# Causal mask of a softmax: from a TensorE product to VectorE's row-maximum operation

## The edit

The mask product goes. VectorE's maximum becomes one operation that adds the mask tile to the scores, multiplies the sum by -1, writes the result over the scores in PSUM and takes the row minimum of it (starting from `LARGEST`), which is the negated maximum. The exponential reads the negated row with a scale of -1. A tile `causal` of 1024 columns in bf16, of which each row takes the last w, is set up at the start.

```diff
--- before.py
+++ after.py
@@ -38,6 +38,7 @@
 SCALE = float(1.0 / np.sqrt(HD))
 EPS, EPS_RWKV = 1e-5, 1e-12
 BIG = 1e30
+LARGEST = 3e38
 THETA = 1000000.0
 ROUND = 12582912.0
 
@@ -302,6 +303,7 @@
         ident = square[:, 0, :]
         square16 = sb("square16", [P, 3, P], BF16)
         ones16 = sb("ones16", [P, P], BF16)
+        causal = sb("causal", [P, T], BF16)
         ones = sb("ones", [P, P])
         small = sb("small", [P, C_ALL])
         cols = sb("cols", [P, 2, 8])
@@ -761,7 +763,7 @@
                         act.wait_ge(S["max_ready"], n + 1)
                         act.activation(probs[:, i % 2, k, 0:w],
                                        ps[:, 2 * slot_n:2 * slot_n + 2, :].rearrange("p b n -> p (b n)")[:, 0:w], ACT.Exp,
-                                       bias=negmax[:, m:m + 1], accum_out=rowsum[:, r:r + 1]).then_inc(S["exp_done"], 1)
+                                       bias=negmax[:, m:m + 1], scale=-1.0, accum_out=rowsum[:, r:r + 1]).then_inc(S["exp_done"], 1)
                     if what == "high":
                         m = turns_before(i) + k
                         act.wait_ge(S["turn_done"], TURNS * gg + m + 1)
@@ -1002,6 +1004,7 @@
                     last.then_inc(S["xT_ready"], 1)
 
             dve.memset(ones[:], 1.0)
+            dve.memset(causal[:, 0:T - P], 0.0)
             link(dve.memset(ones16[:], 1.0))
 
             def attention(f):
@@ -1018,6 +1021,7 @@
                 if f == 0:
                     dve.wait_ge(S["square_in"], 16)
                     dve.tensor_copy(square16[:], square[:]).then_inc(S["consts_ready"], 1)
+                    link(dve.tensor_copy(causal[:, T - P:T], square[:, 1, :]))
                     dve.wait_ge(S["cols_in"], 16 * 8)
                 n_turn[0] += 1
                 for half in range(2):
@@ -1069,8 +1073,10 @@
                     if what == "max":
                         s, w, m = 2 * grp.slot(("scores", i, k)), (i % NT + 1) * P, (i % 2) * REP + k
                         dve.wait_ge(S["scores_ready"], softmax_n(gg, i, k) + 1)
-                        dve.tensor_reduce(negmax[:, m:m + 1], ps[:, s:s + 2, :].rearrange("p b n -> p (b n)")[:, 0:w],
-                                          AX.X, ALU.max, negate=True).then_inc(S["max_ready"], 1)
+                        row = ps[:, s:s + 2, :].rearrange("p b n -> p (b n)")[:, 0:w]
+                        dve.tensor_tensor_reduce(out=row, in0=row, in1=causal[:, T - w:T], scale=-1.0, scalar=LARGEST,
+                                                 op0=ALU.add, op1=ALU.min, accum_out=negmax[:, m:m + 1]
+                                                 ).then_inc(S["max_ready"], 1)
                     if what == "low":
                         m = turns_before(i) + k
                         dve.wait_ge(S["probsT_high"], TURNS * gg + m + 1)
@@ -1441,10 +1447,7 @@
                         for b in range(i // 4 + 1):
                             n1 = min(512, w - 512 * b)
                             last = products(ps[:, 2 * s + b, 0:n1], q, parts(keysT, slice(512 * b, 512 * b + n1)),
-                                            True, b < i // 4)
-
-                        last = pe.matmul(ps[:, 2 * s + i // 4, (i % 4) * P:(i % 4 + 1) * P], square16[:, 0, :], square16[:, 1, :],
-                                         start=False, stop=True)
+                                            True, True)
                         last.then_inc(S["scores_ready"], 1)
                     if what == "turn":
                         m = turns_before(i) + k
```

## The program it belongs to

```python
def attention(x, wq, wk, wv, wo):
    ...
    k = jnp.repeat(k, rep, axis=2)
    v = jnp.repeat(v, rep, axis=2)
    scores = jnp.einsum('bqhd,bkhd->bhqk', q, k) / np.sqrt(HD)
    causal = jnp.tril(jnp.ones((s, s), dtype=bool))
    scores = jnp.where(causal[None, None], scores, jnp.finfo(scores.dtype).min)
    probs = jax.nn.softmax(scores, axis=-1)
    out = jnp.einsum('bhqk,bkhd->bqhd', probs, v).reshape(b, s, H * HD)
    return out @ wo

x = x + 0.5 * _L0_ffn_ref(_layernorm(x, axis=-1), ...)    # attention, then experts
x = x + _L0_attn_ref(_layernorm(x, axis=-1), ...)         # recurrent layer
x = x + 0.5 * _L0_ffn_ref(_layernorm(x, axis=-1), ...)    # attention, then experts
```

## Where the time went without the edit

| | |
|---|---|
| time, median of 3 runs | 1351.36 us (1350.53 to 1351.88) |
| profiled execution: its own time, span | 1353.19 us, 1351.4 us |
| mean granted TensorE clock | 0.928 |
| busy: TensorE products | 1173.8 us (87%) |
| busy: VectorE, ScalarE, GpSimd | 956.3 us (71%), 771.2 us (57%), 598.9 us (44%) |
| row maxima (L1072), 256 of them | 191.4 us, mean 752 ns |
| exponentials (L762), 256 of them | 189.5 us, mean 741 ns |

### Its profile

How to read it: one execution, slowest core, us unless ns; L and a number is a source line. 1 busy time by engine, 2 the same in 40 slices (tenths; PEclk the granted TensorE clock), 3 DMA queues, 4 the chain that set the end, 5 groups by cost and what they waited for, 6 DMA issues and landing times.

```text
span 1351.4 us, 18618 instructions
## 1 busy us (share of the span) xinstructions
PE 1173.8 (87%) x6576; PEld 973.6 (72%) x6576; DVE 956.3 (71%) x1799; ACT 771.2 (57%) x1510; POOL 598.9 (44%) x450
## 2 busy tenths in 40 slices
PE   5799999999999399972388689999999999849994
PEld 4688888888787378851278578878878878638883
DVE  6677777777787757648757767777777788667773
ACT  5566566666564167742453666656566665427772
POOL 4664675675610034521412376566566460014541
PEclk9899999999999589995788899999999999859997
DMA  4100100100000941124100200010010000192113
GB/s 127 36 0 2 35 1 1 35 1 1 1 1 1 319 160 51 52 71 155 51 1 1 66 1 1 1 36 1 4 33 1 1 1 1 51 349 91 53 51 116
DMA packets 48651, 66.29 MB, mean 49 GB/s; under 512 B 5808, under 2 KB 34352, under 8 KB 48432
## 3 DMA queue, kind: packets, MB, share of 16 engines
q1 hardware_dynamic: 42032, 50.94, 11.6%
q0 software_dynamic: 4416, 12.06, 2.9%
q10 hardware_dynamic: 2112, 2.10, 0.4%
HBM read 54.86 MB, written 10.22 MB: 48 GB/s over the span
## 4 chain that ended last, share of the span: by engine, by line
PE 78%; DVE 10%; ACT 4%; DMA 2%; issue 2%; POOL 2%; SPq 0%; DVEq 0%; POOLq 0%; ACTq 0%
PE ps L1389 20%; PE ps L1391 19%; PE ps L1390 19%; PE ps L1458 9%; PE ps L1518 6%; PE ps L1506 2%; PE ps L1446 1%; DVE h L1093 1%; POOL probs L695 1%; DMA xs<-rows_dram,token_of 1%; PE ps L1526 1%; PE ps L1489 1%; PE ps L1361 1%; ACT probs L762 1%; DVE negmax L1072 1%
## 5 line engine op out<-in xcount | busy, mean ns | idle before, releaser
L762 ACT ACTIVATE probs<-ps,negmax 128x128 f32<-128x128 f32 (+7 forms) x256 | 189.5, 741 | 115.6 <-DVE negmax L1072 114.0
L768 ACT ACTIVATE probsT<-ps 128x512 fp32r<-128x512 f32 x288 | 171.1, 598 | 120.7 <-PE ps L1458 118.2
L1077 DVE TENSOR_TENSOR probsT<-ps,probsT 128x512 fp32r<-128x512 f32 x288 | 196.3, 685 | 54.0 <-ACT probsT L768 52.5
L1072 DVE TENSOR_REDUCE negmax<-ps 128x1 f32<-128x128 f32 (+7 forms) x256 | 191.4, 752 | 52.4 <-PE ps L1446 50.8
L619 POOL TENSOR_TENSOR crossed<-crossed,rope 128x512 f32<-128x512 f32 x70 | 91.1, 1301 | 232.5 <-ACT crossed L749 232.5
L1458 PE MATMUL ps<-square,probs 128*128 128x128 f32 x1152 | 170.6, 274 | 5.9 <-DVE values L1067 5.9
L666 POOL DMA_INDIRECT xs<-rows_dram,token_of x46 | 68.5, 1490 | 215.3 <-DVE token_of L1168 183.7
L1458 PEld LDWEIGHTS ps<-square,probs 128*128 128x128 f32 x1152 | 135.4, 141 | 29.6 <-DVE values L1067 6.2
L1093 DVE SCALAR_TENSOR_TENSOR h<-ps,rowinv,h 128x256 f32<-128x256 f32 x256 | 122.9, 481 | 46.6 <-PE ps L1391 34.5
L1389 PE MATMUL ps<-keysT,queriesT 128*128 128x512 f32 (+3 forms) x384 | 143.3, 373 | 12.7 <-ACT probs L762 6.7
L1176 DVE TENSOR_TENSOR parts<-experts,parts 128x1024 fp32r<-128x1024 f32 x92 | 112.2, 1225 | 49.8 <-ACT parts L808 49.2
(11 more groups left out here) (237 smaller groups left out, 2891.1 us busy)
## 6 DMA issues: line engine op xcount, KB each, us to landing
experts<-in_L_ffn_w_dram SPq DMA_DIRECT2D x48, 512.0 KB, 10.2
w_in<-in_L_ffn_wq_dram SPq DMA_DIRECT2D x8, 512.0 KB, 4.0
wo_in<-in_L_ffn_wo_dram SPq DMA_DIRECT2D x8, 512.0 KB, 5.7
rows_dram<-probs ACTq DMA_DIRECT2D x4, 512.0 KB, 10.1
probs<-y_dram SPq DMA_DIRECT2D x8, 256.0 KB, 4.5
mixT<-y_dram SPq DMA_DIRECT2D x8, 256.0 KB, 5.6
probs<-in_L_attn_x_dram SPq DMA_DIRECT2D x2, 512.0 KB, 4.7
w_in<-in_L_ffn_wk_dram SPq DMA_DIRECT2D x8, 128.0 KB, 4.8
```

The lines of the kernel that those rows point to most:

```text
L762: act.activation(probs[:, i % 2, k, 0:w], ps[:, 2 * slot_n:2 * slot_n + 2, :].rearrange("p b n -> p (b n)")[:, 0:w], ACT.Exp, bias=negmax[ ...
L768: act.activation(probsT[:, m % 3, 0, :], ps[:, 4 + m % 2, :], ACT.Copy).then_inc(S["probsT_high"], 1)
L1072: dve.tensor_reduce(negmax[:, m:m + 1], ps[:, s:s + 2, :].rearrange("p b n -> p (b n)")[:, 0:w], AX.X, ALU.max, negate=True).then_inc(S["m ...
L1077: dve.tensor_tensor(probsT[:, m % 3, 1, :], ps[:, 4 + m % 2, :], probsT[:, m % 3, 0, :].bitcast(F32), ALU.subtract).then_inc(S["probsT_low ...
```

## Expected

The prediction took TensorE to bound the two attention stages, with 93% of the chain of waits. It summed 1351.4 - 31 (mask products removed) + 7 (VectorE's longer operation) = 1327 us, range 1317 to 1346.

## Timing with the edit

New time over old: 0.9872, so faster.

The changed kernel takes 1333.97 us (median of 4 runs, 1333.47 to 1335.06) beside 1351.62 us for the kernel before: a ratio of 0.9872, 95% interval 0.9854 to 0.9889, or 17.7 us less. The profiled execution spans 1332.4 us.

What follows compares the result with a forecast made beforehand.

Steps and rivals of the forecast that it cites:

- TensorE bounds attention: Both attention stages: TensorE sets the time, busy 286.17 of 290 us and carrying 93% of the chain of waits.
- each mask product was worth 0.13 us: Attention stages, TensorE: 256 mask products removed at about 0.13 us each, 33 us, of which 31 us on the chain.
- the time would be given back by other waits: Follow-up without mask product: TensorE would wait longer for other engines afterwards, time within 2 us of 1334; no chance given.
- VectorE's operation would give back 7 us: Row maxima in attention: of 21 us added to VectorE, a third, 7 us, lands on the path.
- The price of the operation: VectorE's new row maximum: 692 ns at 512 columns from PSUM, beside 688 ns for the plain reduction.
- the 21 us of accumulator reads: VectorE in attention: 256 accumulator reads of 84 ns, 21 us, raising its share from 75% to about 85%.
- The removed term: TensorE in attention: the mask products' removal saves 31 us on the path.
- the added term: VectorE's row maximum in attention: later maxima and later subtractions that feed TensorE add 7 us to the path.
- The case in which it would have ended slower: Attention: writing masked scores into PSUM doubles VectorE's operation, maxima go from 172 to about 340 us, near 1420 us; slower 0.10.
- The constant tile's setup: Setting up the constant mask tile costs under 1 us.

## Looking back

### Why the prediction was right: the product's slot, in three sizes, and a VectorE operation that cost almost nothing

**The main cause.** The change saves 17.7 us (1351.62 to 1333.97) because the two attention stages are bound by TensorE and 256 mask products have left it. With the mask product left out and VectorE's old maximum kept, the kernel took 1330.35 us, 20.9 us less than before (interval of the ratio 0.9832 to 0.9865). With the mask product kept and VectorE's new operation put in, it took 1353.03 us, 1.8 us more (1.0002 to 1.0022). One part alone gives the gain, the other takes back a little, and the sum of both, 19.1 us less, is near what the change gave.

**That TensorE bounds attention: right.** It carried 93% of the chain of waits from 100 to 390 us before and carries 90% of it from 100 to 382 us after, at a granted clock of 1.00 in both. The stages shrank from 407.1 and 407.0 us to 397.8 and 398.1 us; the part outside them did not (537.3 and 536.5 us, the spans of 1351.4 and 1332.4 us less the stages).

**That each mask product was worth 0.13 us, 33 us for 256 and 31 us on the path: too large, the first of two steps that missed.** The spacing of starts was the right measure (the mask product's own record of 0.23 us is not), but the prediction read it at one place and took it for all. The rows that it read give 0.47 - 0.35 = 0.12 us and not 0.13, so 31 us in full and 29 us with its factor of 93%. In the changed kernel's trace the products around the 256 masks have come together by 23.1 us. Three kinds of places pay less than 0.12 us. The first: 82 masks are followed by a turn (four 128-column products) and not by a product with parts. In the kernel before, in TensorE's timeline:

```profile
248.29 0.28 PE L1391 MATMUL ps<-keysT,queriesT 128*128 128x256 f32 x1
...
248.41 0.10 PEld L1446 LDWEIGHTS ps<-square 128*128 128x128 bf16 x1
248.41 0.23 PE L1446 MATMUL ps<-square 128*128 128x128 bf16 x1
248.42 0.42 PEld L1458 LDWEIGHTS ps<-square,probs 128*128 128x128 f32 x4
248.48 0.61 PE L1458 MATMUL ps<-square,probs 128*128 128x128 f32 x4
...
248.81 0.19 PEld L1389 LDWEIGHTS ps<-keysT,queriesT 128*128 128x128 f32 x1
248.84 0.42 PE L1389 MATMUL ps<-keysT,queriesT 128*128 128x384 f32 x1
...
249.14 0.47 ACT L762 ACTIVATE probs<-ps,negmax 128x256 f32<-128x256 f32 x1 [0.61 <-DVE negmax L1072]
```

and the same place in the changed kernel:

```profile
242.93 0.28 PE L1397 MATMUL ps<-keysT,queriesT 128*128 128x256 f32 x1
...
243.05 0.60 PE L1461 MATMUL ps<-square,probs 128*128 128x128 f32 x4
...
243.41 0.42 PE L1395 MATMUL ps<-keysT,queriesT 128*128 128x384 f32 x1
...
243.78 0.47 ACT L764 ACTIVATE probs<-ps,negmax 128x256 f32<-128x256 f32 x1 [0.49 <-DVE negmax L1077]
```

From 248.29 to 248.84 are 0.55 us, from 242.93 to 243.41 are 0.48: 0.07 us saved, not 0.12, and 0.07 is also the median of the 82 (0.055 to 0.08 by the width of the row's last score product).

The second: 40 masks stand behind a last score product of only 128 columns and in front of a product with parts. Their median is 0.075 us. The other 134, behind 256 columns or more, give 0.12 us (0.115 to 0.14 by width and by what follows). An estimate from the three medians, 134 x 0.12 + 40 x 0.075 + 82 x 0.07, is 25 us.

The third: at 27 of the 256 places nothing came back. At 26 of them the changed kernel's TensorE waits for ScalarE or VectorE. Before, where a projection needs the PSUM slot that an exponential still reads (timeline; in brackets the idle time and its releaser):

```profile
249.27 0.34 PE L1391 MATMUL ps<-keysT,queriesT 128*128 128x384 f32 x1
249.45 0.10 PEld L1446 LDWEIGHTS ps<-square 128*128 128x128 bf16 x1 [0.16 <-issue]
249.45 0.23 PE L1446 MATMUL ps<-square 128*128 128x128 bf16 x1
249.51 0.19 ACT L762 ACTIVATION_READ_ACCUMULATOR probs<-ps,negmax 128x1 f32 x1
...
249.75 0.19 PEld L1389 LDWEIGHTS ps<-tokT,w_qkv 128*128 128x128 f32 x1 [0.21 <-ACT probs L762]
```

The same place in the changed kernel:

```profile
243.84 0.34 PE L1397 MATMUL ps<-keysT,queriesT 128*128 128x384 f32 x1
244.15 0.19 ACT L764 ACTIVATION_READ_ACCUMULATOR probs<-ps,negmax 128x1 f32 x1
...
244.39 0.19 PEld L1395 LDWEIGHTS ps<-tokT,w_qkv 128*128 128x128 f32 x1 [0.54 <-ACT probs L764]
```

From the last score product to the projection's weight load it was 0.48 us and is 0.55. TensorE's weight port comes 0.54 us early instead of having a mask to load, and waits for the same exponential. The chain share had hinted at a smaller price: the mask's 2.3% of 290 us over 96 masks is 0.07 us each, which for 256 is 18 us. That reading is too small for the term, as 23.1 us came back around the masks; it comes near the 17.7 us of the whole change by chance.

**That the time would be given back by other waits: not in the sum, and part of it was.** Within the stages, away from the masks, the intervals grew by 3.7 us with the mask product left out and the old maximum kept, and by 5.0 us in the changed kernel. Of the 5.0 us, 2.6 stand at eight places (0.17 to 0.47 us each) where TensorE's weight load waits for an exponential in both kernels, and longer now. One of them, before and in the changed kernel:

```profile
272.96 0.19 PEld L1389 LDWEIGHTS ps<-keysT,queriesT 128*128 128x128 f32 x1 [0.45 <-ACT probs L762]
```

```profile
267.34 0.19 PEld L1395 LDWEIGHTS ps<-keysT,queriesT 128*128 128x128 f32 x1 [0.78 <-ACT probs L764]
```

A TensorE that comes earlier waits longer for an exponential that did not become as much earlier.

**That VectorE's operation would give back 7 us: too large, the second step that missed.** The price of the operation was read well from the recurrent stage's operation with accumulator: 692 ns there, 700 ns here at 512 columns, against 688 ns for the reduction. The Trainium skill, "VectorE: DVE Perf Modes", section on the TRN2 errata, gives (N+151)/0.96 for an fp32 `tensor_tensor` add, an estimate of 691 ns at 512; the trace agrees with it within 2%. Wrong was the 21 us of accumulator reads as occupation of VectorE. They are recorded at 142 ns each, 36 us for 256, yet VectorE's busy time rose by 8.3 us only, since a read starts while its operation's record still runs (0.08 us before its end, by the median), and the next operation need not wait until the read's record ends. VectorE's timeline in the changed kernel:

```profile
241.05 0.42 DVE L1077 CUSTOM_DVE_ANT_0 ps<-ps,causal 128x256 f32<-128x256 f32 x1
...
241.39 0.14 DVE L1077 DVE_READ_ACCUMULATOR2_ANT negmax<- 128x1 f32 x1
...
241.56 0.47 ACT L764 ACTIVATE probs<-ps,negmax 128x256 f32<-128x256 f32 x1 [0.38 <-DVE negmax L1077]
```

With another operation ready behind it, the next one starts as soon after a 512-column maximum as before: 0.61 us in both kernels, by the medians. What grows is the way to the exponential, 241.05 to 241.56 here: at 512 columns it starts at the earliest 0.78 us after the maximum's start instead of 0.71, at 256 columns 0.52 instead of 0.46 by the medians. These 0.07 us count only where TensorE waits for an exponential, as at the projection above, and there they meet a mask product that no longer stands ahead of the maximum: from the last score product's start to the exponential's start it is 0.85 us before (248.29 to 249.14) and 0.85 after (242.93 to 243.78). By the medians at 256 columns it is 0.85 us in both, 0.78 with the mask product left out and the old maximum kept, and 0.92 with the mask product kept and the new operation put in. So the two changes cancel on this way, and at a wait for an exponential the changed kernel is no earlier than the kernel before.

**How the sum came near.** It was 31 - 7 = 24 us, and 17.7 were measured. The removed term was 8 us too high (31, against 23), the waits elsewhere in the stages were missing from it (3.7 us with the mask product alone left out), and the added term was more than 5 us too high (7, against 1.5 within the stages and 1.8 for the whole kernel with the mask product kept). The mistakes offset each other in part. With the sizes measured within the stages the sum is 23.4 (around the masks, with the mask product alone left out) - 3.7 - 1.5 = 18.2 us, which is what the stages of the changed kernel gave. That the time of 1333.97 us lies inside the range of 1317 to 1346, 7 us above the predicted 1327, is in part luck of this kind.

**The case in which it would have ended slower.** That VectorE would come to bound the stage, near 1420 us, did not happen: the write into PSUM added 12 ns to the 688. The prediction put the maxima at 172 us there, doubled to 340, but the page before has 191.4 us, which doubled are 383. VectorE's share would rise from 75% to about 85% by the reads, it said; the 21 us that it named are 2.6 points of two stages of 407 us, and 78% was measured. The constant tile's setup, put at under 1 us, is 0.43 and 0.22 us of VectorE near the start.

### What to carry to other kernels

On an engine that carries 90% of the chain, price a small instruction by the distance between its neighbours' starts, and read that distance at every kind of place where it stands, with what precedes and follows it: here it was 0.12 us between products of 256 columns or more, 0.07 us behind a product of 128 columns or in front of a turn, and nothing where the next step waits for another engine. Small work may go to an engine with a lower share if it fits into an operation which that engine does anyway; then ask for the added delay to its consumer and for the time to its next start, not for the sum of the added records.

### What the runs showed of the hardware

- A 128-column bf16 product between products of 384 columns took 0.12 us of TensorE, a second one behind it 0.056 us (median), at a granted clock of 1.00. Behind a product of 128 columns or in front of a turn the first took 0.07 us. The Trainium skill, "TensorE: Matmul & The Clock Gate", section "Back-to-back issue gap", gives N/2.4 + 2.5 ns between isolated products, an estimate of 56 ns for 128 columns, and says that this under-counts small products in a stream with weight loads. The second mask product, which has a weight load of its own, agrees with the 56 ns, and the first takes twice that.
- The read of the accumulator took 84 ns where the operation wrote to SBUF and 142 ns where it wrote to PSUM (recurrent stage and attention of the same kernels). No run separated this from what else differs between the two.
